# Second expert group's weights laid over attention buffers, and a third buffer for first-layer weights

## The chip, the cores and the metric

One Trainium2 chip, one of its cores. The metric is the device time of one execution in microseconds (us), as a median of several runs; lower is better.

## What is computed

Sixteen batch elements of 528 tokens with 192 features (16 image patches and 512 text tokens) pass through one layer: embeddings, a landmark (Nystrom) attention with 12 heads and 64 landmarks, and a soft mixture of 64 experts. The part around the change, cut from the reference:

```python
x = h + attention(layernorm(h))
...
logits = jnp.einsum('bmd,dnp->bmnp', xn, phin)
d = jax.nn.softmax(logits, axis=1)
c = jax.nn.softmax(logits.reshape(b_, m_, n_ * p_), axis=-1).reshape(b_, m_, n_, p_)
xs = jnp.einsum('bmd,bmnp->bnpd', xn, d)
h = jax.nn.gelu(jnp.einsum('bnpd,ndh->bnph', xs, w1) + b1[None, :, None, :], approximate=False)
ys = jnp.einsum('bnph,nhd->bnpd', h, w2) + b2[None, :, None, :]
y = jnp.einsum('bnpd,bmnp->bmd', ys, c)
```

Each expert sees one token per batch element, so its two weight matrices (192 x 768 and 768 x 192, float32) are read once for sixteen rows of work.

## The kernel before

Five stages follow one another, each a block with one program per engine and a barrier at its end: set-up and embeddings, landmarks, pseudo-inverse, attention, experts, and then the combination. Buffers of a stage are freed at its end and their room is given to the next.

**Attention** (`attention`, from L1288). A loop over the sixteen batch elements. In one turn the front half of element b + 1 (scores, exponentials, `probs` transposes, the products `outA`, `outB`, `out_img`) is interleaved by hand with the tail of element b (projection, norm) and the router of element b - 1. The front half works in `e1` (exponentials), `kl` (masked landmark keys), `qb` (queries), `p1T` (transposed probabilities) and `zb` (values). `kl` and `qb` are read last by the fifth scores product, `e1` by the TensorE transposes `probs4` after it, and `p1T` and `zb` by `out_img`, which comes last. A product's completion raises its slot's "full" semaphore: T for `probs4`, I for `out_img`. SyncE (SP) runs `load` (queries, L1352) and `store` (the router's weights `CT` to DRAM, L1357); the stores of the last elements stand behind its loop. Near the stage's start, SyncE also loads the weights of group 0 of the experts (`load_experts`, L1881, its transfers at L1887 and L1890) into `w1[0]` and `w2[0]`, which have room of their own.

**Experts** (`experts`, from L1893). The 64 experts go in 16 groups of G = 4. For each, TensorE runs `layer1` (L1971: 48 matmuls on `w1`, then 16 for the bias), ScalarE the GELU (L2005), TensorE six transposes (L1982), VectorE a copy (L2015), and TensorE `layer2` (L1990: 48 matmuls on `w2`); VectorE copies the result out (L2018) and SyncE stores it (L1922). TensorE takes the groups strictly in turn: layer 1 and 2 of one, then of the next. Each group's weights are two transfers of 2304 KB, one for each layer, both on SyncE's queue. There are two buffers for each layer, used by turns (u = 0, 1). SyncE loads group 1 when the stage begins, since `w1[1]` and `w2[1]` are allocated only after the attention stage has given its buffers back; then, in a loop, it waits for `first[u]` (layer 1 of that buffer's group done), loads the next first-layer weights, waits for `second[u]`, loads the second-layer weights, and stores the result:

```python
load_experts(sp, c, t, 0, 1)
with sp.Fori(0, turns - 1) as i:
    for u in range(2):
        load_experts(sp, c, t, i + 1, u)
        store(i, u)
```

Behind the loop SyncE reads back the router's weights (L1930), the second bias and the expert results (L1914) for the combination. In what follows, groups are numbered 0 to 15 and batch elements too.

Of the kernel before, what the change touches and what calls it, by code (L numbers as in the profile page):

```python
# [15 lines left out]
P = 128  # L16
# [157 lines left out]
def build(nc, t):  # L174
    with ExitStack() as ctx:
# [3 lines left out]
        def sem(name):  # L179
            return ctx.enter_context(nc.semaphore(name))  # L180
# [52 lines left out]
        names = ("w1_in", "w2_in", "first", "second")  # L233
        c.w1_in, c.w2_in, c.first, c.second = ([sem(f"ex_{n}_{u}") for u in range(2)] for n in names)
# [7 lines left out]
        c.w1 = [sb("ex_w1_0", [P, G // 2, 3 * F])]  # L242
        c.w2 = [sb("ex_w2_0", [P, G, FC, H])]
        with ExitStack() as work:
            attention(nc, c, t, lambda n, s, d=F32: sb("at_" + n, s, d, work), sem)
        c.w1.append(sb("ex_w1_1", [P, G // 2, 3 * F]))
        c.w2.append(sb("ex_w2_1", [P, G, FC, H]))
# [1040 lines left out]
def attention(nc, c, t, sb, sem):  # L1288

    qb = sb("qb", [P, 2, N])  # L1290
    kl = sb("kl", [P, 12, M])
    zb = sb("zb", [P, PAIRS, 2 * D])
    e1 = sb("e1", [P, TILES, NH * M])
    p1T = sb("p1T", [P, PAIRS, N])
# [50 lines left out]
    with nc.Block() as block:  # L1345
        @block.sync
        def _(sp):
            give(sp, [shifted, h_in], [c_stored], F_, R_)
            def load(b):

                sp.wait_ge(F_.full("scores4"), ONE + b * F_.uses["S0"])
                sp.dma_start(qb[:], c.q_dram[bass.ds(b, 1)].rearrange("b p k n -> (b p) k n")).then_inc(q_in, 16)  # L1352

            def store(b):
                R_.wait_free(sp, "eCT", b + 1)
                R_.wait_free(sp, "xsT", b + 1)
                sp.dma_start(c.c_dram[bass.ds(b, 1)].rearrange("b n t -> (b n) t"), CT[:]).then_inc(c_stored, 16)  # L1357
            load(0)
            load(1)
            for q in range(2):  # L1360
                sp.dma_start(c.b1[M * q:M * q + 32], t["L0_ffn_b1"].rearrange("(m q) h -> q m h", q=2)[q]).then_inc(c.b1_in, 16)
            load_experts(sp, c, t, 0, 0)
            load(2)
            with sp.Fori(0, B - 3) as b:
                load(b + 3)
                store(b)
            store(B - 3)
            store(B - 2)
            store(B - 1)
            sp.wait_ge(c_stored, DMA + 16 * B)  # L1370

        @block.gpsimd
        def _(gp):
# [30 lines left out]
            ch.link(nc.gpsimd.memset(zb[:], 0.0))  # L1404
# [15 lines left out]
        def _(te):  # L1420
            def scores(k, b):
# [9 lines left out]
                klf = kl[:].rearrange("p h m -> p (h m)")  # L1431
# [449 lines left out]
def load_experts(sp, c, t, i, u):  # L1881

    e0 = i * (2 * G) + G * u
    if not isinstance(i, int):
        sp.wait_ge(c.first[u], ONE + i)
    pairs = t["L0_ffn_w1"][bass.ds(e0, G)].rearrange("(a q) r h -> a (q r) h", q=2)
    sp.dma_start(c.w1[u][:], pairs.rearrange("a (p k) h -> p a (k h)", k=3)).then_inc(c.w1_in[u], 16)  # L1887
    if not isinstance(i, int):
        sp.wait_ge(c.second[u], ONE + i)
    sp.dma_start(c.w2[u][:], t["L0_ffn_w2"][bass.ds(e0, G)].rearrange("n (p c) d -> p n c d", c=FC)).then_inc(c.w2_in[u], 16)  # L1890


def experts(nc, c, t, sb, sem):  # L1893
# [10 lines left out]
    w1_in, w2_in, first, second = c.w1_in, c.w2_in, c.first, c.second  # L1904
# [11 lines left out]
    with nc.Block() as block:  # L1916
        @block.sync
        def _(sp):
            give(sp, [*first, *second, *gelu, *turned_in, *ys_in], [*ys_out])
            def store(i, u):  # L1920
                sp.wait_ge(ys_in[u], ONE + i + 1)
                sp.dma_start(c.y_dram[bass.ds(i * (2 * G) + G * u, G)].rearrange("n b d -> (n b) d"), ys[:, u, :]  # L1922
                             ).then_inc(ys_out[u], 16)
            load_experts(sp, c, t, 0, 1)
            with sp.Fori(0, turns - 1) as i:
                for u in range(2):
                    load_experts(sp, c, t, i + 1, u)
                    store(i, u)
# [28 lines left out]
        def _(te):  # L1957
            def layer1(i, u):
                te.wait_ge(w1_in[u], i * 16 + 16)
                te.wait_ge(xg_in[u], 2 * i + 2)  # L1960
                te.wait_ge(gelu[u], ONE + i)
                for k in range(4):
                    for a in range(G // 2):
                        for part in range(2):
                            for q in range(2):
                                rows, g = slice(M * q, M * q + M), 2 * a + part
                                x = xg[rows, u, k, a, :] if k < 3 else pick[rows, u, a, :]
                                w = w1[u][rows, a, F * k:F * k + F] if k < 3 else c.b1[rows, :]
# [178 lines left out]
```

## Time and profile before

| | us |
|---|---|
| median of 3 runs | 1570.58 |
| lowest, highest run | 1567.1, 1570.91 |
| the profiled execution, its own time | 1569.74 |
| its span, first to last instruction | 1567.7 |
| TensorE busy (share of the span) | 1265.6 (81%) |
| VectorE busy | 1000.1 (64%) |
| ScalarE busy | 734.6 (47%) |
| GpSimd busy | 466.7 (30%) |
| mean granted TensorE clock | 0.902 of full speed |
| weights of the experts | 32 transfers of 2304 KB, 17.8 us from issue to landing (median) |

All times in the trace count from the first instruction of the profiled execution. The shares are averages over stages of very different kinds: set-up and landmarks, an attention stage that ends at about 1356 us, the experts' stage to about 1541 us, and the combination. A change in one stage has to be read in that stage's stretch. A wait for a transfer appears as idle time of the engine that needs it.

### The profile page before, as it was taken

To read this page: it belongs to the slowest core of one execution; us is meant where nothing else is said; L and a number is where in the kernel's file an instruction comes from. 1 tells how busy PE (TensorE), PEld (TensorE's weight loads), DVE (VectorE), ACT (ScalarE), POOL (GpSimd) and SP (SyncE) were. 2 spreads that over 40 slices of the span, in tenths; PEclk is the share of its full clock that TensorE was granted. 3 is DMA by queue.
4 is the path that set the end of the run, shared out by engine and by line. 5 is a ranking of instruction groups with operands and counts; after the bars stand their busy time and mean duration, and the time that the engine had idled before them with its cause. 6 is when DMAs were issued, how large, how long until landed. Compare 5 with 4: busy or idle time off the path is not lost. (4 is left out here: it accounts for less than half of the span.)

```text
span 1567.7 us, 37074 instructions
## 1 busy us (share of the span) xinstructions
PE 1265.6 (81%) x13608; PEld 876.2 (56%) x13608; DVE 1000.1 (64%) x2776; ACT 734.6 (47%) x1566; POOL 466.7 (30%) x528
## 2 busy tenths in 40 slices
PE   5119888989889889799997888888888887667766
PEld 3117666657667667699994544554454444333334
DVE  4847878979788875666654776776677676111115
ACT  2126766757667655445552455455445544211100
POOL 2367767677667640221201111010111100000000
PEclk9558999999999999899997999999999999688888
DMA  5012222222222210000003010010001000399997
GB/s 106 21 41 75 69 82 68 61 72 69 73 79 64 66 47 38 23 23 23 4 23 152 16 32 21 17 31 21 17 17 31 21 17 4 149 422 423 423 423 265
DMA packets 53189, 142.22 MB, mean 91 GB/s; under 512 B 8225, under 2 KB 30150, under 8 KB 48966
## 3 DMA queue, kind: packets, MB, share of 16 engines
q1 hardware_dynamic: 34902, 112.22, 19.0%
q0 software_dynamic: 12288, 25.18, 6.5%
q10 hardware_dynamic: 5920, 3.64, 0.8%
q8 instruction: 65, 1.06, 0.3%
q14 instruction: 14, 0.11, 0.0%
HBM read 118.94 MB, written 22.07 MB: 90 GB/s over the span
## 5 line engine op out<-in xcount | busy, mean ns | idle before, releaser
L701 PE MATMUL psum<-lm_k,lm_ql 128*128 128x64 f32 (+1 forms) x384 | 124.8, 457 | 30.3 <-ACT lm_p L890 30.3
L680 PE MATMUL psum<-lm_hnT,late_room 96*128 96x288 f32 (+1 forms) x384 | 105.4, 419 | 18.4 <-ACT lm_hnT L807 18.4
L701 PEld LDWEIGHTS psum<-lm_k,lm_ql 128*128 128x128 f32 x384 | 70.1, 205 | 84.6 <-issue 84.6
L890 ACT ACTIVATE lm_p<-psum,lm_small 128x576 f32<-128x576 f32 x96 | 70.8, 738 | 74.7 <-DVE lm_small L1012 73.3
L1722 DVE TENSOR_REDUCE at_neg<-psum 128x12 f32<-128x768 f32 (+1 forms) x80 | 76.0, 950 | 25.7 <-PE psum L1436 19.1
L1611 ACT ACTIVATE at_e<-at_e 128x768 f32<-128x768 f32 (+1 forms) x80 | 67.0, 838 | 51.6 <-DVE at_e L1723 51.6
L680 PEld LDWEIGHTS psum<-lm_hnT,late_room 96*128 96x128 f32 x384 | 71.4, 196 | 34.6 <-issue 20.4
L1445 PE MATMUL psum<-const,at_e 128*128 128x128 f32 x480 | 68.9, 280 | 26.3 <-ACT at_p1T L1606 22.3
L1606 ACT ACTIVATE at_p1T<-psum 128x256 f32<-128x256 f32 (+3 forms) x160 | 60.2, 427 | 56.9 <-PE psum L1445 56.5
L1208 PE MATMUL psum<-pi_r,pi_q 64*64 64x80 f32 (+1 forms) x2304 | 83.6, 226 | 3.8 <-DVE pi_r L1260 3.8
L2015 DVE COPY ex_hT<-psum 128x768 f32<-128x768 f32 x16 | 15.3, 957 | 110.7 <-PE psum L1982 110.7
L1012 DVE TENSOR_REDUCE lm_small<-psum 128x1 f32<-128x576 f32 x96 | 72.4, 754 | 21.0 <-PE psum L701 20.0
L1227 ACT ACTIVATE pi_q<-psum 128x480 f32<-128x480 f32 x96 | 54.7, 570 | 64.2 <-PE psum L1201 64.2
L2005 ACT ACTIVATE ex_hs<-psum 128x768 f32<-128x768 f32 x16 | 13.0, 810 | 152.3 <-PE psum L1971 152.3
L1208 PEld LDWEIGHTS psum<-pi_r,pi_q 64*64 64x64 f32 x2304 | 79.9, 133 | 5.4 <-DVE pi_r L1260 5.4
L258 POOL DMA_INDIRECT got<-in_L_txt_npi_table,idx_b x64 | 71.4, 1115 | 23.2 <-issue 23.2
L1723 DVE TENSOR_TENSOR at_e<-psum,at_neg 128x768 f32<-128x768 f32 (+1 forms) x80 | 76.4, 955 | 2.8
L1445 PEld LDWEIGHTS psum<-const,at_e 128*128 128x128 f32 x480 | 53.4, 142 | 42.4 <-ACT at_p1T L1606 29.1
L1400 POOL COPY h<-at_hw 128x768 f32 (+1 forms) x16 | 13.2, 822 | 210.5 <-DVE at_hw L1752 210.5
L258 POOL DMA_INDIRECT got<-modal_seg_table,idx_b x64 | 68.5, 1070 | 19.5 <-issue 19.5
L258 POOL DMA_INDIRECT got<-in_L_txt_word_table,idx_b x64 | 65.9, 1030 | 21.2 <-issue 18.6
L258 POOL DMA_INDIRECT got<-in_L_txt_posi_table,idx_b x64 | 63.1, 987 | 22.6 <-issue 22.6
(293 smaller groups left out, 3199.9 us busy)
## 6 DMA issues: line engine op xcount, KB each, us to landing
ex_w<-in_L_ffn_w SPq DMA_DIRECT2D x32, 2304.0 KB, 17.8
q_rows<-lm_q SPq DMA_DIRECT2D x16, 528.0 KB, 3.2
at_qb<-q_rows SPq DMA_DIRECT2D x16, 528.0 KB, 3.5
attn_rows<-lm_x SPq DMA_DIRECT2D x16, 192.0 KB, 3.4
pi_x_in<-attn_rows SPq DMA_DIRECT2D x16, 192.0 KB, 2.6
out<-h SPq DMA_DIRECT2D x16, 192.0 KB, 2.3
out<-h ACTq DMA_DIRECT2D x16, 192.0 KB, 2.5
router_rows<-at_CT SPq DMA_DIRECT2D x16, 132.0 KB, 2.3
```

Of the source, the lines that this page charges most:

```text
L258: gp.indirect_dma_start(out=c.got[:, k, r, :], out_offset=None, in_=t[table] if table else c.pair_dram, in_offset=bass.IndirectOffsetOnAxi ...
L680: last = nc.tensor.matmul(ps[:, bank(product), 0:width], c.wT[:, e, lo:lo + P], hnT[:, e, c0:c0 + width], start=(e == 0), stop=(e == 1))
L701: last = nc.tensor.matmul(ps[:, bank(f"sim3_{p}") + c0 // 512, 0:n], ql[:, 2 * p:2 * p + 2, :], src[:, c0:c0 + n], start=True, stop=True)
L890: nc.scalar.activation(p3[:, p % 3, :], src, ACT.Exp, bias=small[:, 3, p:p + 1], accum_out=small[:, 4, p:p + 1]).then_inc(exp3, 1)
L1012: nc.vector.tensor_reduce(small[:, 3, p:p + 1], src, AX.X, ALU.max, negate=True).then_inc(max3, 1)
L1208: last = nc.tensor.matmul(bb[s][at, p, lo:EV], q[at, s, p, 0:M], r[at, s, p, lo:EV], start=True, stop=True)
L1227: nc.scalar.activation(q[:, s], a[s], ACT.Copy).then_inc(q_in[s], 1)
L1445: last = nc.tensor.transpose(out[:, P * p:P * p + P], e1[:, k, HW * p:HW * p + HW], c.ident)
L1606: return nc.scalar.activation(dst, src, ACT.Copy, scale=scale)
L1611: nc.scalar.activation(e1[0:n, k, :], e1[0:n, k, :], ACT.Exp).then_inc(exp_in, 1)
L1722: ch.link(nc.vector.tensor_reduce(neg[0:n, k % 2, :], src, AX.X, ALU.max, negate=True))
L1723: nc.vector.tensor_tensor(e1[0:n, k, :].rearrange("p (h m) -> p h m", m=M), src, neg[0:n, k % 2, :].unsqueeze(2).to_broadcast([n, NH, M]), ...
```

## The change

The second buffers `w1[1]` and `w2[1]` are now allocated before the attention stage. The attention stage no longer has `e1`, `kl`, `p1T`, `qb` and `zb` of its own: `e1` and `kl` are laid into `w1[1]`, and `p1T`, `qb` and `zb` into `w2[1]`. SyncE loads group 1 at the end of the attention stage: the first-layer weights once `probs4` of the last element is complete, the second-layer weights once its `out_img` is. After the attention stage a third first-layer buffer, `w1[2]`, is allocated; first-layer weights now go round three buffers and are loaded one group further ahead, at the place where the group before the last one has finished layer 1. SyncE's loop over the groups is written out. TensorE, ScalarE, VectorE and GpSimd execute the same instructions in the same order; only the buffers and one semaphore count differ.

```diff
@@ -230,8 +230,9 @@
                 pseudo_inverse(nc, c, lambda n, s, d=F32: sb("pi_" + n, s, d, work), sem)
-        names = ("w1_in", "w2_in", "first", "second")
-        c.w1_in, c.w2_in, c.first, c.second = ([sem(f"ex_{n}_{u}") for u in range(2)] for n in names)
+        names = ("w2_in", "first", "second")
+        c.w2_in, c.first, c.second = ([sem(f"ex_{n}_{u}") for u in range(2)] for n in names)
+        c.w1_in = [sem(f"ex_w1_in_{u}") for u in range(3)]
         c.b1, c.b1_in = sb("ex_b1", [P, F]), sem("ex_b1_in")
@@ -239,12 +240,11 @@
         c.ct_in, c.b2_in, c.y_in = sem("co_ct_in"), sem("co_b2_in"), sem("co_y_in")
-        c.w1 = [sb("ex_w1_0", [P, G // 2, 3 * F])]
-        c.w2 = [sb("ex_w2_0", [P, G, FC, H])]
+        c.w1 = [sb(f"ex_w1_{u}", [P, G // 2, 3 * F]) for u in range(2)]
+        c.w2 = [sb(f"ex_w2_{u}", [P, G, FC, H]) for u in range(2)]
         with ExitStack() as work:
             attention(nc, c, t, lambda n, s, d=F32: sb("at_" + n, s, d, work), sem)
-        c.w1.append(sb("ex_w1_1", [P, G // 2, 3 * F]))
-        c.w2.append(sb("ex_w2_1", [P, G, FC, H]))
+        c.w1.append(sb("ex_w1_2", [P, G // 2, 3 * F]))
         with ExitStack() as work:
@@ -1287,11 +1287,14 @@
-    qb = sb("qb", [P, 2, N])
-    kl = sb("kl", [P, 12, M])
-    zb = sb("zb", [P, PAIRS, 2 * D])
-    e1 = sb("e1", [P, TILES, NH * M])
-    p1T = sb("p1T", [P, PAIRS, N])
+    lent1 = c.w1[1][:].rearrange("p a f -> p (a f)")
+    lent2 = c.w2[1][:].rearrange("p n f d -> p (n f d)")
+    keys_at, qb_at, zb_at = TILES * NH * M, PAIRS * N, PAIRS * N + 2 * N
+    e1 = lent1[:, 0:keys_at].rearrange("p (k m) -> p k m", k=TILES)
+    kl = lent1[:, keys_at:keys_at + 12 * M].rearrange("p (h m) -> p h m", m=M)
+    p1T = lent2[:, 0:qb_at].rearrange("p (k n) -> p k n", k=PAIRS)
+    qb = lent2[:, qb_at:zb_at].rearrange("p (k n) -> p k n", k=2)
+    zb = lent2[:, zb_at:zb_at + PAIRS * 2 * D].rearrange("p (k d) -> p k d", k=PAIRS)
     neg = sb("neg", [P, 2, NH])
@@ -1349,7 +1352,7 @@
                 sp.wait_ge(F_.full("scores4"), ONE + b * F_.uses["S0"])
-                sp.dma_start(qb[:], c.q_dram[bass.ds(b, 1)].rearrange("b p k n -> (b p) k n")).then_inc(q_in, 16)
+                sp.dma_start(qb, c.q_dram[bass.ds(b, 1)].rearrange("b p k n -> (b p) k n")).then_inc(q_in, 16)
...
@@ -1359,12 +1362,17 @@
                 sp.dma_start(c.b1[M * q:M * q + 32], t["L0_ffn_b1"].rearrange("(m q) h -> q m h", q=2)[q]).then_inc(c.b1_in, 16)
-            load_experts(sp, c, t, 0, 0)
+            load_first(sp, c, t, 0)
+            load_second(sp, c, t, 0)
             load(2)
...
                 store(b)
+            F_.wait_full(sp, "probs4", B - 1)
+            load_first(sp, c, t, 1)
             store(B - 3)
+            F_.wait_full(sp, "out_img", B - 1)
+            load_second(sp, c, t, 1)
             store(B - 2)
@@ -1878,16 +1886,15 @@
-def load_experts(sp, c, t, i, u):
-
-    e0 = i * (2 * G) + G * u
-    if not isinstance(i, int):
-        sp.wait_ge(c.first[u], ONE + i)
-    pairs = t["L0_ffn_w1"][bass.ds(e0, G)].rearrange("(a q) r h -> a (q r) h", q=2)
-    sp.dma_start(c.w1[u][:], pairs.rearrange("a (p k) h -> p a (k h)", k=3)).then_inc(c.w1_in[u], 16)
-    if not isinstance(i, int):
-        sp.wait_ge(c.second[u], ONE + i)
-    sp.dma_start(c.w2[u][:], t["L0_ffn_w2"][bass.ds(e0, G)].rearrange("n (p c) d -> p n c d", c=FC)).then_inc(c.w2_in[u], 16)
+def load_first(sp, c, t, g):
+
+    pairs = t["L0_ffn_w1"][G * g:G * g + G].rearrange("(a q) r h -> a (q r) h", q=2)
+    sp.dma_start(c.w1[g % 3][:], pairs.rearrange("a (p k) h -> p a (k h)", k=3)).then_inc(c.w1_in[g % 3], 16)
+
+
+def load_second(sp, c, t, g):
+
+    sp.dma_start(c.w2[g % 2][:], t["L0_ffn_w2"][G * g:G * g + G].rearrange("n (p c) d -> p n c d", c=FC)).then_inc(c.w2_in[g % 2], 16)
...
@@ -1901,7 +1908,7 @@
     names = ("xg_in", "gelu", "turned", "turned_in", "ys_in", "ys_out")
-    w1_in, w2_in, first, second = c.w1_in, c.w2_in, c.first, c.second
+    first, second, w2_in = c.first, c.second, c.w2_in
     xg_in, gelu, turned, turned_in, ys_in, ys_out = ([sem(f"ex_{n}_{u}") for u in range(2)] for n in names)
@@ -1919,13 +1926,17 @@
                 sp.wait_ge(ys_in[u], ONE + i + 1)
-                sp.dma_start(c.y_dram[bass.ds(i * (2 * G) + G * u, G)].rearrange("n b d -> (n b) d"), ys[:, u, :]
+                sp.dma_start(c.y_dram[i * (2 * G) + G * u:i * (2 * G) + G * u + G].rearrange("n b d -> (n b) d"), ys[:, u, :]
                              ).then_inc(ys_out[u], 16)
-            load_experts(sp, c, t, 0, 1)
-            with sp.Fori(0, turns - 1) as i:
-                for u in range(2):
-                    load_experts(sp, c, t, i + 1, u)
-                    store(i, u)
+            load_first(sp, c, t, 2)
+            for g in range(2, GROUPS):
+                i, u = (g - 2) // 2, g % 2
+                if g + 1 < GROUPS:
+                    sp.wait_ge(first[u], ONE + i + 1)
+                    load_first(sp, c, t, g + 1)
+                sp.wait_ge(second[u], ONE + i + 1)
+                load_second(sp, c, t, g)
+                store(i, u)
             for i in range(B // 2 - 1):
@@ -1956,7 +1967,8 @@
             def layer1(i, u):
-                te.wait_ge(w1_in[u], i * 16 + 16)
+                g3 = 2 * i + u
+                te.wait_ge(c.w1_in[g3 % 3], 16 * (g3 // 3 + 1))
                 te.wait_ge(xg_in[u], 2 * i + 2)
@@ -1965,7 +1977,7 @@
                                 x = xg[rows, u, k, a, :] if k < 3 else pick[rows, u, a, :]
-                                w = w1[u][rows, a, F * k:F * k + F] if k < 3 else c.b1[rows, :]
+                                w = w1[g3 % 3][rows, a, F * k:F * k + F] if k < 3 else c.b1[rows, :]
                                 w = w.rearrange("p (n s c) -> p s n c", s=2, c=3)[:, part]
```

Where the change moves instructions is SyncE's program. First, the end of the attention stage and the start of the experts' stage. In these rows `at_T_full` and `at_I_full` are the semaphores of `probs4` and `out_img`, `ex_first_0` and `ex_second_0` those of a group's layers; `128x2x2304` is a transfer of first-layer weights, `128x4x1152` one of second-layer weights, and the digit in `ex_w_0` is the buffer's. Before:

```order
L1364 COMPARE_AND_BRANCH
L1357 DMA router_rows<-at_CT 64x528 [waits at_R0_free,at_R1_free] x3
L1345 UNCONDITIONAL_BRANCH [waits at_c_stored]
L1917 UNCONDITIONAL_BRANCH [waits barrier_Pool_Activation_PE_DVE_SP_release]
L1887 DMA ex_w_1<-in_L_ffn_w 128x2x2304
L1890 DMA ex_w_1<-in_L_ffn_w 128x4x1152
```

After:

```order
L1368 COMPARE_AND_BRANCH
L1892 DMA ex_w_1<-in_L_ffn_w 128x2x2304 [waits at_T_full]
L1360 DMA router_rows<-at_CT 64x528 [waits at_R0_free,at_R1_free]
L1897 DMA ex_w_1<-in_L_ffn_w 128x4x1152 [waits at_I_full]
L1360 DMA router_rows<-at_CT 64x528 [waits at_R0_free,at_R1_free] x2
L1348 UNCONDITIONAL_BRANCH [waits at_c_stored]
L1924 UNCONDITIONAL_BRANCH [waits barrier_Pool_Activation_PE_DVE_SP_release]
L1892 DMA ex_w_2<-in_L_ffn_w 128x2x2304
L1892 DMA ex_w_0<-in_L_ffn_w 128x2x2304 [waits ex_first_0]
```

Group 1's two transfers stood behind the barrier; now they stand among the last three stores of the attention stage, and the first transfer behind the barrier is the first-layer weights of group 2, into the third buffer. The first transfer that waits for layer 1 of group 0 now brings group 3.

Second, SyncE in the experts' stage at the end of the groups. Before, the body of the loop, run seven times:

```order
L1887 ISA [waits ex_first_0]
L1887 DMA ex_w_0<-in_L_ffn_w 128x2x2304
L1890 DMA ex_w_0<-in_L_ffn_w 128x4x1152 [waits ex_second_0]
L1922 ISA [waits ex_ys_in_0]
L1922 DMA expert_rows<-ex_ys 128x192
L1887 ISA [waits ex_first_1]
L1887 DMA ex_w_1<-in_L_ffn_w 128x2x2304
L1890 DMA ex_w_1<-in_L_ffn_w 128x4x1152 [waits ex_second_1]
L1922 ISA [waits ex_ys_in_1]
L1922 DMA expert_rows<-ex_ys 128x192
```

After, the last rows of the written-out groups, up to the reading back of the router's weights:

```order
L1892 DMA ex_w_2<-in_L_ffn_w 128x2x2304 [waits ex_first_1]
L1897 DMA ex_w_1<-in_L_ffn_w 128x4x1152 [waits ex_second_1]
L1929 DMA expert_rows<-ex_ys 128x192 [waits ex_ys_in_1]
L1892 DMA ex_w_0<-in_L_ffn_w 128x2x2304 [waits ex_first_0]
L1897 DMA ex_w_0<-in_L_ffn_w 128x4x1152 [waits ex_second_0]
L1929 DMA expert_rows<-ex_ys 128x192 [waits ex_ys_in_0]
L1897 DMA ex_w_1<-in_L_ffn_w 128x4x1152 [waits ex_second_1]
L1929 DMA expert_rows<-ex_ys 128x192 [waits ex_ys_in_1]
```

In the loop's body the two transfers of a group follow each other, so that the program ended with layers 1 and 2 of group 14 and layers 1 and 2 of group 15. Now first-layer weights stand one group ahead: layer 1 of group 15 (`ex_w_0`, behind `ex_first_0` of group 12) comes before layer 2 of group 14, and layer 2 of group 15 alone is last.

## Rows read from the trace of the kernel before

**Rows 1.** The page's transfer rate in 40 equal slices of the span.

```profile
GB/s 106 21 41 75 69 82 68 61 72 69 73 79 64 66 47 38 23 23 23 4 23 152 16 32 21 17 31 21 17 17 31 21 17 4 149 422 423 423 423 265
```

**Rows 2.** By stretch: length, PE, PEld, DVE, ACT, POOL busy, PEclk, DMA share, GB/s.

```profile
1400.00:1450.00 50.00, 37.11 (x536) 17.77 (x536) 5.26 (x8) 6.58 (x7) 2.22 (x10) 0.83 1.02 423
```

**Rows 3.** SyncE's timeline, experts' stage: start, us, line, operation, count.

```profile
1356.89 0.41 SPq L1887 DMA_DIRECT2D ex_w<-in_L_ffn_w  x1
...
1363.52 0.38 SPq L1887 DMA_DIRECT2D ex_w<-in_L_ffn_w  x1
1368.44 0.38 SPq L1890 DMA_DIRECT2D ex_w<-in_L_ffn_w  x1
...
1514.16 0.37 SPq L1890 DMA_DIRECT2D ex_w<-in_L_ffn_w  x1
```

**Rows 4.** TensorE's timeline, experts' stage: start, us, line, operation, count [idle before].

```profile
1357.89 4.10 PE L1971 MATMUL psum<-ex_w,ex_xg 64*32 64x384 f32 x48 [5.04 <-POOL ex_xg L1953]
1361.70 1.56 PE L1971 MATMUL psum<-ex_b,ex_pick 64*32 64x384 f32 x16
...
1377.44 2.64 PE L1971 MATMUL psum<-ex_w,ex_xg 64*32 64x384 f32 x48 [0.54 <-DMA ex_w<-in_L_ffn_w]
...
1503.83 2.64 PE L1971 MATMUL psum<-ex_w,ex_xg 64*32 64x384 f32 x48
...
1510.26 3.84 PE L1990 MATMUL psum<-ex_w,ex_hT 128*32 128x192 f32 x48 [1.05 <-DVE ex_hT L2015]
1515.03 2.65 PE L1971 MATMUL psum<-ex_w,ex_xg 64*32 64x384 f32 x48 [0.93 <-DMA ex_w<-in_L_ffn_w]
...
1521.48 2.16 PE L1990 MATMUL psum<-ex_w,ex_hT 128*32 128x192 f32 x48 [1.05 <-DVE ex_hT L2015]
1526.38 3.50 PE L1971 MATMUL psum<-ex_w,ex_xg 64*32 64x384 f32 x48 [2.75 <-DMA ex_w<-in_L_ffn_w]
1529.60 1.49 PE L1971 MATMUL psum<-ex_b,ex_pick 64*32 64x384 f32 x16
1532.06 0.95 PE L1982 MATMUL psum<-const,ex_hs 128*128 128x128 f32 x6 [0.97 <-ACT ex_hs L2005]
1534.06 3.84 PE L1990 MATMUL psum<-ex_w,ex_hT 128*32 128x192 f32 x48 [1.05 <-DVE ex_hT L2015]
```

**Rows 5.** Who waited for whom, 1355 to 1540: us in total, times, longest.

```profile
PE psum L1971 <- DMA ex_w<-in_L_ffn_w: 18.0, 10, 2.8
```

**Rows 6.** Timeline of all engines at the end of the attention stage.

```profile
1304.97 0.88 PE L1445 MATMUL psum<-const,at_e 128*128 128x128 f32 x6 [0.96 <-ACT at_p1T L1606]
...
1310.23 43.73 SPq L1357 DMA_DIRECT2D router_rows<-at_CT  x3
...
1314.08 0.24 PE L1470 MATMUL psum<-at_p1T,const 128*32 128x16 f32 x4
...
1331.67 0.59 ACT L1606 ACTIVATE at_CT<-psum 64x512 f32<-64x512 f32 x1 [3.01 <-PE psum L1536]
```

**Rows 7.** The weight buffers from 1300 on: transfers from issue to landing.

```profile
DMA to landing us min/median/max: 9.5/17.9/20.2
```

**Rows 8.** Transfers issued from 1280 on: count, KB each, median us to landing.

```profile
landk<-router_rows SPq DMA_DIRECT2D x3, 264.0 KB, 11.0
V<-expert_rows SPq DMA_DIRECT2D x2, 336.0 KB
router_rows<-at_CT SPq DMA_DIRECT2D x4, 132.0 KB, 2.3
```

**Rows 9.** Timeline of all engines while group 0's weights arrive.

```profile
851.97 0.84 ACT L1611 ACTIVATE at_e<-at_e 128x768 f32<-128x768 f32 x1
```

**Rows 10.** The page's costliest groups, the attention exponential: busy, mean ns.

```profile
L1611 ACT ACTIVATE at_e<-at_e 128x768 f32<-128x768 f32 (+1 forms) x80 | 67.0, 838 | 51.6 <-DVE at_e L1723 51.6
```

**Rows 11.** TensorE in stretches of 2 us: busy (count), PEclk, DMA share, GB/s.

```profile
1490.00:1492.00 2.00, 0.00 (x0) 1.00 1.02 422
...
1494.00:1496.00 2.00, 2.00 (x36) 0.50 1.07 436
```

More of the change, by code:

```diff
@@ L1403, in _ @@
             keys(0)
-            ch.link(nc.gpsimd.memset(zb[:], 0.0))
+            ch.link(nc.gpsimd.memset(zb, 0.0))
             values(0)
@@ L1430, in scores @@
                 out = score_columns(k)
-                klf = kl[:].rearrange("p h m -> p (h m)")
+                klf = kl.rearrange("p h m -> p (h m)")
                 nc.tensor.matmul(out[0:n, 512:768], qb[:, 1, c0:c0 + n], klf[:, 512:768], start=True, stop=True)
```

## Prediction

> **What bounds the kernel now.** I read the views from coarse to fine. The page's row of transfer rates [rows 1] cuts the span into 40 slices of 39.2 us: in the first thirty-four the core moves 4 to 152 GB/s, mostly under 80, the thirty-fifth mixes, and the four after it move 422 to 423 GB/s. Those are the experts' stage. In the table by stretch [rows 2] the transfer engines are full there (share 1.02, 423 GB/s), while TensorE is busy 37.11 of 50 us. The weights come in 2304 KB transfers, 2.36 MB each, so one takes 2.36 MB / 423 GB/s = 5.58 us. SyncE's timeline [rows 3] shows the first of the stage's 30 issued at 1356.89 and the last at 1514.16.
>
> TensorE's timeline [rows 4] says who waits. Layer 1 of group 2 starts at 1377.44 behind a landing of ex_w, and layer 1 of group 15 at 1526.38, behind a landing too. That is 13 groups in 148.94 us, **11.46 us a group**: two weight transfers (11.16) and one 96 KB store. The waits [rows 5] give the other side: TensorE stood 18.0 us for ex_w, in 10 waits. From its first matmul at 1357.89 to the end of layer 2 of group 15, at 1534.06 + 3.84 = 1537.90, are 180.0 us; without those waits 162.0. So the stage is bound by its transfers, and at most 18 us could go before TensorE itself bounds it.
>
> **The change part by part, costs in order.**
>
> *The early loads.* SyncE now waits for the last probs4 product, whose transposes end at 1304.97 + 0.88 = 1305.85, and for out_img, whose matmuls end at 1314.32 [rows 6]. A weight transfer with nothing ahead of it lands 9.5 us after its issue, the smallest of the stage [rows 7]. So group 1 lands at about 1315.4 and 1323.8, and is wanted only when layer 2 of group 0 is done, which releases the issue at 1368.44 [rows 3]. Queued behind SyncE's first new wait is the store of batch element 13; it is issued at 1310.23 [rows 6], after 1305.85, so the wait does not hold it. In the queue it now stands behind 5.58 us of weights: instead of 2.3 us [rows 8] it takes some 6, landing at about 1316. Who waits for it is the next write of CT, at 1331.67 [rows 6]: 15 us of cover, and beyond them each us would count in full. The second new wait ends at 1314.32, and the next store comes after 1331.67. That the engines run slower under the transfer is not seen either: the same load of group 0 runs early in this stage (the twenty-second slice, 152 GB/s x 39.2 us = 6.0 MB [rows 1]), and the exponential under it took 0.84 us [rows 9] against a mean of 0.838 over the stage [rows 10]. I take **0** for the attention stage; from the rows a loss of one store's 2.3 us is the most I can build.
>
> *The shorter stream.* Two transfers and their share of the rest leave the full stretch. In the kernel before, the last wait is that of layer 1 of group 15 for the 29th transfer. Now first-layer weights run a group ahead, so the last wait is that of layer 2 of group 14 for its second-layer weights, the 27th of 28. Two places fewer at the measured pace: **-11.46**.
>
> The Trainium skill (DMA: Bandwidth & Descriptors, section Where 436 GB/s comes from) holds that a transfer from HBM into SBUF is bound by the HBM side at about 358 GB/s. By an estimate from that figure a group's 4.72 MB would take 13.2 us, this term would be -13.2 and the whole -10.4. The table's 423 GB/s [rows 2] speaks against it, so it is not used.
>
> *A gap at the start.* Before, two transfers were queued at 1356.89. Now it is one, landing at 1366.4; the next needs layer 1 of group 0 to be done, and SyncE's row for that is 1363.52 [rows 3]. Alone it lands at 1373.0; back to back it would at 1366.4 + 5.58 = 1372.0. That is **+1.0** (bounds 0 and 1.5). After it the queue stays full: the next issues fall at 1368.44, then about 1372 and 1377, ahead of the third landing at about 1378.6; later two to three transfers stand in the queue.
>
> *The end of the chain.* Behind the last landing stood 11.52 us (1526.38 to 1537.90): layer 1, GELU, transposes, copy and layer 2 of group 15, at the low clock. Now layer 2 of group 14 stands ahead of these. A layer 2 takes 2.16 us at the high and 3.84 at the low clock; behind a wait the clock falls part way in, so I take 3.0. For the rest the rows give 8.61 (1515.03 to 1521.48 + 2.16), 10.27 (1503.83 to 1510.26 + 3.84) and 11.52; I take 10.3, since in that row too layer 1 follows a layer 2 without a wait. 13.3 - 11.5 = **+1.8** (bounds 2.16 + 8.61 - 11.52 = -0.8 and 3.84 + 11.52 - 11.52 = +3.8).
>
> *What hides the rest.* Unrolling SyncE's loop costs nothing: its issues take 0.4 us [rows 3] and it waits between them. Behind the last weights, landing at about 1521.8, the queue drains the router's rows, seven transfers of 264 KB, and two of 336 KB [rows 8], 2.58 MB or 6.1 us, to about 1528. Layer 2 of group 15 would end at 1526.38 - 11.46 + 1.0 + 13.3 = 1529.2, one us later, and its store comes after that; if the chain ended at the early bound, up to 1.5 us would be lost here. The combine stage moves as it is.
>
> **Sum:** -11.46 + 1.0 + 1.8 = -8.7 us. The profiled execution took 1569.74 (span 1567.7), so 1561.0; the median of the runs, 1570.58, is 0.84 above it, which gives **1562**. Its own range from the bounds is -12.3 to -6.2, so 1558 to 1564.5.
>
> **The rivals.** *TensorE's clock takes the place of the transfers.* The clock fell behind waits: it was 1.00 in the empty stretch after 1490 and 0.50 from 1494 on [rows 11], levels 2.4 and 1.2 GHz. Behind the wait of 2.75 us layer 1 took 3.50 us (1526.38), behind one of 0.93 us only 2.65 (1515.03). The changed kernel waits before layer 2, next to the 1.05 us for the copy, so TensorE's empty stretch at the high clock grows to some 1.05 + 11.46 - 8.61 = 3.9 us. If the clock then falls in every group, layer 1 and 2 cost 7.68 + 3.84 = 11.52 us a group, and with layer 1 low throughout, as in group 0 (1357.89 to 1361.70 + 1.56 = 5.37 us, against 1526.38 to 1529.60 + 1.49 = 4.71 in group 15), 12.2. Over 13 groups that is 0.9 to 9.6 us given back; the middle, 5.3, makes **1567**. For it: group 15 already runs so. Against it: with the chain near 11.46 the waits vanish, and layer 1 after no wait ran high (1503.83). Chance 0.11. The Trainium skill (TensorE: Matmul & The Clock Gate, section HAM oscillation) says that a wait for a transfer can re-throttle the array each time, so that every piece of work behind one starts cold. That would be this rival; the trace agrees behind the long waits and not behind the short ones.
>
> *The low clock stays, and the kernel gets slower.* If it held throughout, the six transposes too would take up to twice their 0.95 us (1532.06), and a group up to 5.37 + 0.97 + 1.90 + 1.05 + 3.84 = 13.1 us. (13.1 - 11.46) x 13 = 21 given back, **1583**. It decides from 12.1 us a group on, where 8.7 / 13 = 0.67 eats the whole gain. Against it: group 0 began low, 4.10 us for 48 matmuls, and group 2 took 2.64 for the same; the mean clock of the stretch is 0.83 [rows 2]. Chance 0.04, with any hold-up of the attention stage.
>
> *The change does not do what it says.* If either new wait came through late, or the transfers did not run beside the attention stage, group 1 would land no earlier than now and the time would be **1570**. The semaphores are raised by products at 1305.85 and 1314.32 in either kernel, so little speaks for it. Chance 0.03.
>
> **How the numbers follow.** A measurement of this kernel tells about 0.3%, 4.7 us, from no change; that line is 1565.9. The forecast, with 0.82, lies under it. The first rival straddles it, mostly within, as does the third: 0.14 for no change. Slower by more: 0.04. The range starts at 1557, a little under the early bound, and ends at 1568, past the middle of the first rival and past the late bound with a store's 2.3 us on top, leaving its far end and the slower case out.
>
> **What would show it.** Right: 28 weight transfers issued in the stage and two at about 1306 and 1314; DMA near 423 GB/s until about 1522 and not 1532; TensorE's waits for ex_w before layer 2 and some 9 us in sum; the last layer 2 ending at about 1529; attention's end still at 1356. Wrong: a group's period over 11.5 us with no waits for ex_w (the clock), a gap in the transfers after 1366 of more than 2 us, or an experts' stage that starts late.

## The result, and the profile after

The changed kernel took **1560.52 us**, the median of 12 runs (1556.45 to 1566.65), beside 1570.62 for the kernel before in as many runs (1567.1 to 1574.78). The ratio is **0.9938**, 95% interval 0.9924 to 0.9953: faster by 10.1 us (0.6%), where 8.6 were forecast. The profiled execution took 1560.89 (span 1558.8), 8.85 us less than that of before, so the two traces can be set side by side.

The transfer rate in 40 slices, to compare with [rows 1]:

```profile
GB/s 106 20 41 75 69 74 79 62 68 71 70 85 59 64 54 26 34 24 5 22 24 95 75 32 18 21 17 31 21 17 17 31 21 125 54 408 422 422 422 267
```

The thirty-fourth slice, 4 GB/s before, now moves 125: the weights of group 1, under the attention stage. SyncE's timeline (start, us, line, operation, count; L1892 is a first-layer load, L1897 a second-layer load, L1360 the attention stage's store, L1929 a store of results, L1921 their reading back) has their issues at the two places that the diff names:

```profile
1306.91 0.41 SPq L1892 DMA_DIRECT2D ex_w<-in_L_ffn_w  x1
1311.26 0.48 SPq L1360 DMA_DIRECT2D router_rows<-at_CT  x1
1315.39 0.39 SPq L1897 DMA_DIRECT2D ex_w<-in_L_ffn_w  x1
...
1357.90 6.83 SPq L1892 DMA_DIRECT2D ex_w<-in_L_ffn_w  x2
1369.44 0.37 SPq L1897 DMA_DIRECT2D ex_w<-in_L_ffn_w  x1
...
1510.43 0.37 SPq L1897 DMA_DIRECT2D ex_w<-in_L_ffn_w  x1
...
1524.69 5.99 SPq L1929 DMA_DIRECT2D expert_rows<-ex_ys  x2
1532.15 0.29 SPq L1921 DMA_DIRECT2D V<-expert_rows  x1
```

The attention stage was not seen to pay for them. From SyncE's first issue in it to the first of the experts' stage are 522.33 us (834.56 to 1356.89) before, and 522.58 (835.32 to 1357.90) after:

```profile
834.56 12.93 SPq L1352 DMA_DIRECT2D at_qb<-q_rows  x2
```

```profile
835.32 13.12 SPq L1355 DMA_DIRECT2D ex_w<-q_rows  x2
```

The same stretch took 520.9 to 523.7 us in the six other traces that have the early loads and the third buffer, and 519.98 in third_only, which has no early loads, so executions differ here by some 3 us and a cost of one or two would not show. The experts' stage starts 1.0 us later in this execution; it was 0.8 later already where the attention stage began.

The stretches (length, PE, PEld, DVE, ACT, POOL busy, PEclk, DMA share, GB/s), to compare with [rows 2]:

```profile
1365.00:1366.00 1.00, 0.78 (x6) 0.77 (x6) 0.00 (x0) 0.17 (x1) 0.00 (x0) 1.00 1.09 258
1366.00:1367.00 1.00, 0.18 (x2) 0.00 (x0) 0.78 (x1) 0.00 (x0) 0.00 (x0) 1.00 0.70 230
...
1370.00:1400.00 30.00, 22.94 (x416) 11.46 (x400) 3.94 (x6) 5.81 (x6) 1.77 (x8) 1.00 1.01 414
1400.00:1450.00 50.00, 33.34 (x499) 17.91 (x501) 6.21 (x9) 5.81 (x6) 1.77 (x8) 0.83 1.02 423
...
1524.00:1528.00 4.00, 1.96 (x30) 1.00 (x18) 0.96 (x1) 0.81 (x1) 0.00 (x0) 1.00 1.01 310
```

The pace is the old one, 423 GB/s; there are only two transfers fewer to be made at it. The gap at the start is to be seen between 1365 and 1367, where one transfer is ending alone.

TensorE's timeline (start, us, line, operation, count, idle time before and its releaser; L1983 is layer 1, L2002 layer 2, L1994 the transposes, L2075 the combination), to compare with [rows 4]:

```profile
1358.89 4.10 PE L1983 MATMUL psum<-ex_w,ex_xg 64*32 64x384 f32 x48 [5.03 <-POOL ex_xg L1964]
...
1394.86 2.64 PE L1983 MATMUL psum<-ex_w,ex_xg 64*32 64x384 f32 x48
...
1402.74 3.59 PE L2002 MATMUL psum<-ex_w,ex_hT 128*32 128x192 f32 x48 [2.49 <-issue]
...
1506.31 4.07 PE L2002 MATMUL psum<-ex_w,ex_hT 128*32 128x192 f32 x48 [2.47 <-issue]
...
1517.66 3.46 PE L2002 MATMUL psum<-ex_w,ex_hT 128*32 128x192 f32 x48 [1.53 <-DVE ex_hT L2027]
1521.06 2.88 PE L1983 MATMUL psum<-ex_w,ex_xg 64*32 64x384 f32 x48
...
1527.73 2.16 PE L2002 MATMUL psum<-ex_w,ex_hT 128*32 128x192 f32 x48 [1.05 <-DVE ex_hT L2027]
1535.99 4.24 PE L2075 MATMUL psum<-V,late_room 64*128 64x192 f32 x32 [6.11 <-DMA late_room<-router_rows]
```

From the first matmul of group 0 to the end of the last layer 2 are 1527.73 + 2.16 - 1358.89 = **171.0 us** instead of 180.0, and to the first matmul of the combination 177.10 instead of 186.57. Behind that point the span is 22.81 us and was 23.24. So 1.0 - 9.47 - 0.43 = -8.9 accounts for the whole difference of the two executions.

Layer 1 waits for no weights any more; layer 2 does (waits from 1355 to 1540: us in total, times, longest), where before the wait was [rows 5]. The profile puts most of it down to "issue", not to the DMA, as it did not see what raised the semaphore of the second-layer weights:

```profile
PE psum L2002 <- issue: 18.9, 7, 3.9
...
PE psum L2002 <- DVE ex_hT L2027: 12.0, 9, 2.0
```

These 30.9 us hold the wait for the copy of hT, 16 x 1.05 = 16.8. The other 14.1 are put down to weights, by this subtraction; the profile does not name them.

### The profile page after: what moved, and what is told of

Its sections match the earlier page's. It is cut to its first block and busy times, and to the rows that moved or that the text cites. A ratio compares the mean times of both kernels' runs of the same rounds, so it can differ in the third digit from the quotient of the medians.

```text
span 1558.8 us, 36982 instructions
## 1 busy us (share of the span) xinstructions
PE 1259.9 (81%) x13608; PEld 875.7 (56%) x13608; DVE 1000.5 (64%) x2776; ACT 734.2 (47%) x1566; POOL 464.0 (30%) x528
## 5 line engine op out<-in xcount | busy, mean ns | idle before, releaser
L1619 ACT ACTIVATE ex_w<-ex_w 128x768 f32<-128x768 f32 (+1 forms) x80 | 67.1, 838 | 51.6 <-DVE ex_w L1731 51.6
L1453 PE MATMUL psum<-const,ex_w 128*128 128x128 f32 x480 | 68.9, 280 | 26.3 <-ACT ex_w L1614 22.3
L1614 ACT ACTIVATE ex_w<-psum 128x256 f32<-128x256 f32 (+3 forms) x160 | 60.2, 427 | 56.9 <-PE psum L1453 56.5
L1731 DVE TENSOR_TENSOR ex_w<-psum,at_neg 128x768 f32<-128x768 f32 (+1 forms) x80 | 76.4, 955 | 2.8
L1453 PEld LDWEIGHTS psum<-const,ex_w 128*128 128x128 f32 x480 | 53.4, 141 | 42.3 <-ACT ex_w L1614 29.1
L2002 PE MATMUL psum<-ex_w,ex_hT 128*32 128x192 f32 x768 | 50.6, 433 | 30.9 <-issue 18.9
```

The source lines that it names most:

```text
L1453: last = nc.tensor.transpose(out[:, P * p:P * p + P], e1[:, k, HW * p:HW * p + HW], c.ident)
L1614: return nc.scalar.activation(dst, src, ACT.Copy, scale=scale)
L1619: nc.scalar.activation(e1[0:n, k, :], e1[0:n, k, :], ACT.Exp).then_inc(exp_in, 1)
L1731: nc.vector.tensor_tensor(e1[0:n, k, :].rearrange("p (h m) -> p h m", m=M), src, neg[0:n, k % 2, :].unsqueeze(2).to_broadcast([n, NH, M]), ...
```

## The experiments

The theory: the last wait of the stage stands a number of transfers behind the stage's first issue, at 11.46 us for two, so what counts is how many transfers stand ahead of it and whether the queue is ever empty. Rivals: it is the early loads alone, or the third buffer alone; TensorE's clock sets part of the pace; the time at the end is set by the drain of the queue behind the weights.

In the table "stage" and "last wait ends" count from the first expert matmul: to the end of the last layer 2, and to the start of the layer that waits for weights last (L1 or L2, and its group); "gap" is from the end of the stage to the combination. The kernel before had a median of 1570.6 beside the first five rows under it, and of 1568.64 beside the other four.

| kernel | us, median | ratio, 95% interval | stage | last wait ends | gap |
|---|---|---|---|---|---|
| before | 1570.62 | | 180.01 | 168.49 (L1, 15) | 6.56 |
| after | 1560.52 | 0.9938 (0.9924 to 0.9953) | 171.00 | 158.77 (L2, 14) | 6.10 |
| early_only | 1565.60 | 0.9969 (0.9951 to 0.9987) | 174.29 | 162.94 (L1, 15) | 7.52 |
| third_only | 1570.14 | 0.9996 (0.9975 to 1.0016) | 181.40 | 168.25 (L2, 14) | 5.83 |
| end_swapped | 1560.18 | 0.9936 (0.9913 to 0.9959) | 168.97 | 147.49 (L2, 13) | 8.01 |
| kept_busy | 1562.54 | 0.9945 (0.9927 to 0.9964) | 170.56 | 159.87 (L2, 14) | 9.27 |
| after_again | 1558.75 | 0.9939 (0.9926 to 0.9952) | 170.64 | 157.38 (L2, 14) | 5.84 |
| routers_early | 1560.61 | 0.9942 (0.9929 to 0.9955) | 170.92 | 157.92 (L2, 14) | 5.97 |
| routers_early_swapped | 1561.05 | 0.9957 (0.9942 to 0.9972) | 170.08 | 146.72 (L2, 13) | 5.88 |
| further_ahead | 1556.68 | 0.9929 (0.9916 to 0.9942) | 162.72 | 160.56 (L2, 15) | 8.94 |

### early_only: the early loads without the third buffer

```diff
-        c.w1.append(sb("ex_w1_2", [P, G // 2, 3 * F]))
...
-            load_first(sp, c, t, 2)
             for g in range(2, GROUPS):
...
-                if g + 1 < GROUPS:
-                    sp.wait_ge(first[u], ONE + i + 1)
-                    load_first(sp, c, t, g + 1)
+                sp.wait_ge(first[u], ONE + i + 1)
+                load_first(sp, c, t, g)
```

> The overlay and the two early loads alone: first-layer weights have two buffers again, so after the barrier the first transfer (layer 1 of group 2) can only be issued when layer 1 of group 0 is done, and the order at the end is that of the kernel before. Stage time here means from TensorE's first matmul of group 0 to the end of layer 2 of group 15: 180.0 us before, 171.0 after the change. Theory (the stage is the stream of transfers, counted in places): 28 transfers, but the first lands 15.1 us after the first matmul (5.6 to the end of layer 1, 9.5 to land) where before the third landed at 19.6, so the stage shortens by 4.5 to about 175.5, and the time to about 1566. Rival (the third buffer and the deeper queue bring the gain): nothing without it, 180 and 1570. Rival (the early loads bring it all, the third buffer nothing): 171 and 1561.

Measured: 1565.6 us, stage 174.29. That is half of the gain in time, and 5.7 of the 9.0 us of stage. Its SyncE timeline, its first and last rows of layer 1, and its stretches of 2 us at the stage's start:

```profile
1361.71 0.38 SPq L1891 DMA_DIRECT2D ex_w<-in_L_ffn_w  x1
```

```profile
1357.04 3.76 PE L1980 MATMUL psum<-ex_w,ex_xg 64*32 64x384 f32 x48 [5.03 <-POOL ex_xg L1961]
...
1519.98 3.80 PE L1980 MATMUL psum<-ex_w,ex_xg 64*32 64x384 f32 x48 [2.70 <-DMA ex_w<-in_L_ffn_w]
```

```profile
1358.00:1360.00 2.00, 2.00 (x32) 0.74 (x24) 0.00 (x0) 0.00 (x0) 0.00 (x0) 0.50 0.03 8
1360.00:1362.00 2.00, 1.60 (x32) 0.32 (x16) 0.00 (x0) 0.28 (x1) 0.14 (x1) 0.97 0.00 0
```

The stage's first matmul is at 1357.04, and nothing moves (8 and 0 GB/s) until layer 1 of group 0 has given its buffer back: the first weights are issued 4.67 us behind the first matmul, in the kernel before 1.0 us ahead of it. So -11.46 + 5.67 = -5.8, and the last wait ended 5.55 earlier. That is more than the 4.5 forecast, which had the first issue 5.6 us behind the first matmul.

### third_only: the third buffer without early loads

```diff
-            F_.wait_full(sp, "probs4", B - 1)
-            load_first(sp, c, t, 1)
...
-            F_.wait_full(sp, "out_img", B - 1)
-            load_second(sp, c, t, 1)
...
+            load_first(sp, c, t, 1)
+            load_second(sp, c, t, 1)
             load_first(sp, c, t, 2)
```

> The third first-layer buffer and the new order alone: group 1 is loaded at the stage's start again, now with the first-layer weights of group 2 behind it. Theory: 30 transfers without a gap, so layer 2 of group 14 waits for the 29th as layer 1 of group 15 did before, and stands ahead of the rest of the chain: stage 180.0 + 0.7 to 1.8, so 180.7 to 181.8, time 1571 to 1572. Rival (the deeper queue brings the gain): stage about 173, time about 1563. The attention stage without the early loads should last as long as with them (522.3 before, 522.6 after, from SyncE's first issue in it to its first issue behind it) within 0.5 us.

Measured: ratio 0.9996, stage 181.40. Its TensorE timeline, and its waits in the stage:

```profile
1354.00 3.76 PE L1981 MATMUL psum<-ex_w,ex_xg 64*32 64x384 f32 x48 [5.02 <-POOL ex_xg L1962]
...
1522.25 4.07 PE L2000 MATMUL psum<-ex_w,ex_hT 128*32 128x192 f32 x48 [2.33 <-issue]
```

```profile
PE psum L2000 <- issue: 30.1, 9, 5.6
```

The stage's first matmul is at 1354.00, so the last wait ends at 168.25, that of before at 168.49: again the 29th of 30 transfers, now second-layer weights of group 14 instead of first-layer weights of group 15, with a longer chain behind it. The attention stage missed its forecast: 519.98 us where 522.3 within 0.5 was expected. The third buffer alone gives nothing; with the early loads it is worth the rest of the gain, by filling the queue that stood empty above.

### end_swapped: second-layer weights of group 14 ahead of first-layer weights of group 15

```diff
-                if g + 1 < GROUPS:
+                if g + 2 < GROUPS:
                     sp.wait_ge(first[u], ONE + i + 1)
                     load_first(sp, c, t, g + 1)
                 sp.wait_ge(second[u], ONE + i + 1)
                 load_second(sp, c, t, g)
+                if g + 2 == GROUPS:
+                    load_first(sp, c, t, g + 1)
                 store(i, u)
```

> The changed kernel with the last three weight transfers in another order: layer 2 of group 14, layer 1 of group 15, layer 2 of group 15. Theory (the last wait sets the end): the 27th transfer lands when it does now, 158.8 us into the stage, but only layer 1 and 2 of group 15 stand behind it, 8.6 to 11.5 us, so the stage ends at 167.4 to 170.3, about 169 against 171.0, time about 1559. Rival (the drain of the queue behind the weights or TensorE's own pace sets the end): 171 and no change.

Measured: the stage 2.0 us shorter, 168.97, and the time the same. TensorE waits for weights for the last time before layer 2 of group 13, and both later groups run through. So the stage met its forecast, but not by a wait for the 27th transfer: the 21.5 us behind the last wait (147.49 to 168.97) are TensorE's own work and its chain with the other engines. TensorE's and then SyncE's timeline, and the stretches behind the last weights:

```profile
1506.03 4.07 PE L2004 MATMUL psum<-ex_w,ex_hT 128*32 128x192 f32 x48 [2.57 <-issue]
...
1525.35 2.16 PE L2004 MATMUL psum<-ex_w,ex_hT 128*32 128x192 f32 x48 [1.05 <-DVE ex_hT L2029]
1535.52 4.25 PE L2077 MATMUL psum<-V,late_room 64*128 64x192 f32 x32 [8.01 <-DMA late_room<-router_rows]
```

```profile
1524.50 3.80 SPq L1929 DMA_DIRECT2D expert_rows<-ex_ys  x2
1531.69 0.29 SPq L1921 DMA_DIRECT2D V<-expert_rows  x1
```

```profile
1524.00:1528.00 4.00, 2.46 (x51) 1.57 (x49) 1.31 (x2) 0.00 (x0) 0.00 (x0) 1.00 0.96 277
1528.00:1532.00 4.00, 0.00 (x0) 0.00 (x0) 0.00 (x0) 0.00 (x0) 0.00 (x0) 0.94 0.39 119
```

The row of two stores ends with the last store's issue, 1524.50 + 3.80 = 1528.30; the read of its result is issued when it has landed, at 1531.69: 3.4 us. In the changed kernel the same two rows give 1530.68 to 1532.15, 1.5 us. The store stood behind the router's rows and the earlier results, which were still on the queue, so the two us went there.

### kept_busy: TensorE kept at work while layer 2 waits

Twelve 128x128 matmuls behind the transposes of every group but the last, into a part of PSUM that nobody reads; the loads stand as in the changed kernel.

```diff
+                if 2 * i + u < GROUPS - 1:
+                    for _ in range(12):
+                        nc.tensor.matmul(ps[:, 2 * u, half:half + P], c.ident, c.ident, start=True, stop=True)
```

> The changed kernel with twelve 128x128 matmuls, whose result nobody reads, in each group but the last, behind the transposes, where TensorE waits. They keep the clock high: about 1.00 through the stage in place of 0.8, every layer 2 at 2.16 us. Theory (the stage is bound by transfers): the landings stay, layer 2 of group 14 still starts 158.8 us in, and only what stands behind it is shorter, 2.16 + 6.45 + 2.16 = 10.8 in place of 12.2: stage 169.5, time about 1559. Rival (TensorE's clock bounds the stage): groups fall under 11.0 us and the stage under 166, time under 1556. Rival (TensorE is full and the added work costs): stage over 173.

Measured: 1562.54 us, stage 170.56. Its waits in the stage, its last wait for weights, a stretch, and its SyncE timeline at the stage's start and end:

```profile
PE psum L2005 <- issue: 8.4, 7, 1.3
```

```profile
1520.78 2.16 PE L2005 MATMUL psum<-ex_w,ex_hT 128*32 128x192 f32 x48 [1.23 <-issue]
```

```profile
1400.00:1450.00 50.00, 45.09 (x709) 29.64 (x709) 6.58 (x10) 6.62 (x7) 2.22 (x10) 1.00 1.02 422
```

```profile
1359.92 6.83 SPq L1892 DMA_DIRECT2D ex_w<-in_L_ffn_w  x2
1373.04 0.37 SPq L1897 DMA_DIRECT2D ex_w<-in_L_ffn_w  x1
...
1527.81 4.45 SPq L1929 DMA_DIRECT2D expert_rows<-ex_ys  x2
1536.97 0.29 SPq L1921 DMA_DIRECT2D V<-expert_rows  x1
```

The granted clock was 1.00 through the stretch instead of 0.83, every layer 2 took 2.16 us, and the queue moved 422 GB/s, where it moved 423 in the changed kernel: the transfers set the pace at either clock. The last wait ended at 159.87, no earlier than in the changed kernel (158.77 and 157.38 in its two traces). That it came 1.1 us later fits the added work at the start: the third load of the stage was issued 13.12 us behind the first (1359.92 to 1373.04), in the changed kernel 11.54. Behind the last wait the high clock did help, as forecast: 10.69 us stand there, against 12.23. The time missed its forecast of 1559, since the gap grew from 6.10 to 9.27: the last store took 1536.97 - 1532.26 = 4.7 us.

### after_again, routers_early, routers_early_swapped: the drain taken out of the way

The first is the changed kernel once more, beside the next three. In the second the router's rows and the biases are read in the attention stage's tail; the third also swaps the last loads.

```diff
             load_second(sp, c, t, 1)
+            sp.wait_ge(c_stored, DMA + 16 * (B - 2))
+            for i in range(B // 2 - 1):
+                sp.dma_start(c.CT[i], c.c_dram[2 * i:2 * i + 2].rearrange("b n t -> (b n) t")).then_inc(c.ct_in, 16)
+            for q in range(2):
+                sp.dma_start(c.b2[M * q:M * q + M], t["L0_ffn_b2"]).then_inc(c.b2_in, 16)
...
-            for i in range(B // 2 - 1):
-                sp.dma_start(c.CT[i], c.c_dram[2 * i:2 * i + 2].rearrange("b n t -> (b n) t")).then_inc(c.ct_in, 16)
-            for q in range(2):
-                sp.dma_start(c.b2[M * q:M * q + M], t["L0_ffn_b2"]).then_inc(c.b2_in, 16)
```

> The changed kernel once more, beside the next three on the same chip. Stage time means from TensorE's first matmul of group 0 to the end of layer 2 of group 15, combine start from that first matmul to the first matmul of the combination: 171.0 and 177.1 in the first profile (180.0 and 186.6 before the change). Expected within 0.7 us of both, and a time of about 1560.5.

> The changed kernel, with the seven reads of the router's rows and the two of the second bias moved from behind the weights to the end of the attention stage, after the store of element 13 has landed, where the transfer engines are idle. Theory (the last wait for weights sets the stage, and behind it the queue's drain just about keeps pace): the landings of weights stay, so the stage stays at 171.0; behind it the gap to the combination falls from 6.1 us to the bare chain of copy, store, read-back and bias, 5.5 to 6: time 1560 to 1560.5, no change that can be measured. Rival (the drain already bounds the end): combine start falls by the 4.7 us of those 1.98 MB, time about 1556. The attention stage stays within 0.5 us.

> Both edits: the router's rows early, and the order layer 2 of 14, layer 1 of 15, layer 2 of 15 for the last weights. With the swap alone the stage ended at 169.0 but the combination started no earlier (177.0 against 177.1), 8.0 us behind it. Theory (the drain of the queue took those 2 us): with 1.98 MB less to drain they come through: stage 169.0, gap 5.5 to 6, combine start 174.5 to 175, time about 1558. Rival (it was the store and read-back of the last results, not the router's rows): gap still 7.5 to 8 and 1560.

Measured: after_again 1558.75, ratio 0.9939, the first result once more. With the rows early and the old order nothing changes: stage 170.92, gap 5.97. With both, the gap that the swap had opened is shut, 5.88 instead of 8.01. SyncE's timeline, then TensorE's, of routers_early_swapped:

```profile
1522.59 5.81 SPq L1934 DMA_DIRECT2D expert_rows<-ex_ys  x2
1529.73 0.29 SPq L1926 DMA_DIRECT2D V<-expert_rows  x1
```

```profile
1523.84 3.75 PE L2005 MATMUL psum<-ex_w,ex_hT 128*32 128x192 f32 x48 [1.05 <-DVE ex_hT L2030]
1533.47 4.77 PE L2078 MATMUL psum<-V,late_room 64*128 64x192 f32 x32 [5.88 <-DMA late_room<-router_rows]
```

The store takes 1529.73 - 1528.40 = 1.3 us. So the drain was what the swap ran into. But the combination started at 175.96, only half to one us ahead of the changed kernel's 177.10 and 176.48, where 174.5 to 175 was forecast: the last layer 2 fell to the low clock (3.75 us, at a granted clock of 0.50 from 1524 to 1526), and why it did so is open. No gain in time can be told (1561.05, forecast 1558). The miss is no larger than what runs of one kernel differ by.

### further_ahead: group 2's first layer ahead too

The first-layer weights of group 2 are loaded in the attention stage's tail as well, in three pieces into buffers that are free there, and the second-layer weights have three buffers; what lay in those buffers goes into weight buffers that are free at the end. The stage's stream is 27 transfers, in the order first layer, second layer of each group.

```diff
             load_second(sp, c, t, 1)
+            load_first(sp, c, t, 2)
...
-            load_first(sp, c, t, 2)
-            for g in range(2, GROUPS):
+            load_second(sp, c, t, 2)
+            for g in range(3, GROUPS):
...
-    sp.dma_start(c.w2[g % 2][:], ...)
+    sp.dma_start(c.w2[g % 3][:], ...)
```

> Three transfers early and three buffers for both layers: the first-layer weights of group 2 are also loaded at the end of the attention stage, into rooms that are dead by then (the values, the landmarks and a free part of the shared room), the third first-layer buffer lies there, and a third second-layer buffer takes its place; the router's rows, bias and results go into the buffers of group 13. Transfers in the stage: 27, in the order layer 1, layer 2 of a group. Theory (places in the stream): layer 1 of group 15 waits for the 26th, where before it was the 29th: 168.5 - 3 x 5.58 - 0.35 + 1.5 for the gap at the start = 152.9, and behind it 8.6 to 11.5 us: stage 161.5 to 164.4; the drain of some 10 us behind the last weights (158.5) holds the combination until about 170, against 177.1: time about 1554. Rival (TensorE bounds the stage now): stage over 167, time 1558 or more.

Measured: 1556.68 us, ratio 0.9929; stage 162.72, 8 us less again. TensorE's timeline, SyncE's, and a stretch:

```profile
1506.43 2.65 PE L2000 MATMUL psum<-ex_w,ex_xg 64*32 64x384 f32 x48 [1.46 <-DMA ex_w<-in_L_ffn_w]
...
1513.64 2.16 PE L2020 MATMUL psum<-ex_w,ex_hT 128*32 128x192 f32 x48 [1.81 <-DVE ex_hT L2045]
1524.74 5.19 PE L2093 MATMUL psum<-ex_w 64*128 64x192 f32 x32 [8.94 <-DMA ex_w<-router_rows]
```

```profile
1513.59 3.01 SPq L1946 DMA_DIRECT2D expert_rows<-ex_ys  x2
1521.17 0.29 SPq L1938 DMA_DIRECT2D ex_w<-expert_rows  x1
```

```profile
1512.00:1516.00 4.00, 2.16 (x48) 1.46 (x48) 1.35 (x3) 0.00 (x0) 0.00 (x0) 1.00 1.01 352
```

Layer 2 of group 15 now waits too, 1.81 - 1.05 = 0.76 us for the 27th and last transfer, and behind that stand only its own 2.16 us, where in the changed kernel 12.23 stand behind the last wait. The last wait ends 1.8 us later (160.56), so the stage is 8.3 us shorter, within its forecast; the drain takes 2.8 back (gap 8.94 instead of 6.10; the last store takes 1521.17 - 1516.60 = 4.6 us). In the traces the combination starts at 171.66, 4.8 us ahead of after_again's. But that trace is the fastest of its six executions, 6.2 us under their median. The median is the lowest of all, 2.1 us under after_again's beside it, though the two intervals overlap, and 2.7 over the forecast of 1554.

## Why the prediction was right, point by point

- **Early loads, 0: right, as far as the traces can tell.** 522.58 us against 522.33, above. From the attention stage's first issue to the first expert matmul are 520.97 us in third_only, which has no early loads, and 521.09 in early_only, which has them; but it is 523.33 in the kernel before, which has none either. A cost of less than some 2 us stays open.
- **Shorter stream, -11.46: right, and by the reason given.** The last wait moved to layer 2 of group 14, and ten groups from 1402.74 to 1517.66 took 11.49 us each. early_only had 5.55 us of it and third_only next to nothing (0.24), so the whole takes both halves of the change.
- **Gap at the start, +1.0: a little too low.** The bounds' upper end, 1.5, was right. In both kernels a layer waits for the 7th transfer of the stage (layer 1 of group 4 before, layer 2 of group 4 after), and it starts 43.29 us after the stage's first issue before (1356.89 to 1400.18, 405 GB/s in the table by stretch) and 44.84 after (1357.90 to 1402.74, 392 GB/s): the same 17.5 MB, 1.55 us later. Most of it is lost at two places. Between 1365 and 1367 the engines moved 258 and 230 GB/s, which the forecast had; and from 1370 to 1380 399 GB/s, where before it was 421, which it had not, and the cause of which is open (the rows below, before and then after). In all the last wait ended 168.49 - 158.77 = 9.7 us earlier, and 11.46 - 1.55 = 9.9.

```profile
1370.00:1380.00 10.00, 7.43 (x150) 3.72 (x142) 1.31 (x2) 2.09 (x2) 0.44 (x2) 1.00 1.01 421
```

```profile
1370.00:1380.00 10.00, 7.97 (x158) 3.92 (x150) 1.31 (x2) 2.09 (x2) 0.44 (x2) 1.00 1.01 399
```

- **End of the chain, +1.8: too high.** Layer 2 of group 14 took 3.46, more than the 3.0 taken, but from 1521.06 to 1529.89 are 8.83, not 10.3, since the last layer 2 ran at the high clock (2.16 us, where the row that was taken for it had 3.84): 12.23 - 11.52 = +0.7. The errors, +0.7 up to the last wait and -1.1 behind it, nearly cancel, and the stage came out 9.0 shorter where 8.7 were forecast. That the sum is so close is in part luck; its terms were right in kind and off in size.
- **What hides the rest: right for this kernel, mis-sized for a shorter one.** The drain was put at 2.58 MB / 423 GB/s = 6.1 us, to 1528, and it left up to 1.5 us to be lost. In the stretch from 1524 to 1528 the queue moved 310 GB/s, and 142 from 1528 to 1532. The changed kernel lost nothing (gap 6.10, before 6.56), but the cover was used up: end_swapped, with a stage 2.0 us shorter, lost 1.9 of them in the gap.
- **TensorE's waits, some 9 us: 14.1.** The stage without waits was taken to stay at 162; it fell to 171.0 - 14.1 = 156.9. With the queue ahead of it, TensorE ran the first groups without a wait at the high clock, 8.5 us each behind the first (1358.89 to 1394.86 are four groups, 35.97 us, the first of them at the low clock in its layer 1). So the term of 162 was 5 us too high. That changed nothing here, as the transfers set the end.
- **Rivals.** The clock did fall where layer 2 waited (4.07 us at 1506.31), as the first rival had it, but it did not set the pace: in kept_busy it did not fall, and the queue moved no more (422 GB/s against 423). What it cost stands behind the last wait, 12.23 - 10.69 = 1.5 us. The second rival, a low clock that stays, is out: the mean granted clock from 1400 to 1450 was 0.83 as before, at 11.49 us a group. The third rival is out by the thirty-fourth slice, 125 GB/s.

## What to carry to other kernels

Where a stage streams weights at the full rate, count the transfers that stand ahead of its last wait. The two that were moved under the earlier stage here brought that wait forward by 9.7 of their 11.46 us with the third buffer, and by 5.55 without it, since the queue then stood empty at the stage's start; so an early load needs a free buffer for the load that follows it. The buffer alone gave nothing, and the swap of the last loads gave nothing in the time. And when such a stage is made shorter, look at what is queued behind the last weights, as the stage's last small store has to pass it.

## What was not expected of the hardware

Of a transfer that ends with nothing queued behind it, the last stretch did not keep the rate: 258 GB/s with the engines' share at 1.09, against 423 GB/s with more queued. Behind the weights, where the router's rows and the results are read back, the results in rows of 192 floats, the engines were as full (share 0.96 to 1.01) at 277 to 352 GB/s. From its issue to the reading back of its result, the last store, of 96 KB, took 1.3 to 1.9 us where the queue had nearly drained (before, after and four of the other runs), and 3.0 to 4.7 where it was issued into the drain (early_only, end_swapped, further_ahead, kept_busy).
